# One-hot compares of two fields in one instruction, in a recommendation tower on one core

## The edit

The ring holds two units; a unit is a pair of fields with all 8 chunks. One compare covers one chunk of both fields of a pair (128 x 2 x 256), or of the one field left over where the count is odd. The signal comes from the last compare of four, without a drain. A unit's half is made when TensorE has used that half of the last field of the unit two places back. The ids are loaded in parts of 4 and 5 fields instead of 5 and 5. At most 4 halves of a unit are made ahead, two before the grams. Blocks 4 to 7 look up nine tables by one-hot products instead of ten, so that there are nine tables to load and split, and one field more is gathered in each of those blocks.

```diff
-ONEHOTS = (7, 9, 9, 9, 10, 10, 10, 10)
+ONEHOTS = (7, 9, 9, 9, 9, 9, 9, 9)
...
-    RING = 7
-    IDS_HALF = NO // 2
+    UNIT, RING = 2, 2
+    IDS_PARTS = (slice(0, 2 * UNIT), slice(2 * UNIT, NO))
...
+    UNITS = [-(-o // UNIT) for o in ONEHOTS]
+    UNITS_BEFORE = [sum(UNITS[:n]) for n in range(NB + 1)]
+    LAST_OF_UNIT = [(n, min(UNIT * (u + 1), ONEHOTS[n]) - 1) for n in range(NB) for u in range(UNITS[n])]
...
-        onehot = sb("onehot", [P, RING, HC, BS], F32R)
+        onehot = sb("onehot", [P, RING, UNIT, CHUNKS, BS], F32R)
...
                 for half in range(2):
-                    s = 2 * (LOOKUPS[n] + f) + half
-                    eng.wait_ge(onehot_ready, s + 1)
+                    u = UNITS_BEFORE[n] + f // UNIT
+                    eng.wait_ge(onehot_ready, 2 * u + half + 1)
                     for c in range(HC):
                         for part in (table_hi, table_lo):
-                            mm = eng.matmul(bank(use)[:, 0:BS], part[:, f, half * HC + c, :], onehot[:, s % RING, c, :],
+                            mm = eng.matmul(bank(use)[:, 0:BS], part[:, f, half * HC + c, :],
+                                            onehot[:, u % RING, f % UNIT, half * HC + c, :],
...
             def onehot_half(n, i):
-                f, half = i // 2, i % 2
-                s = 2 * LOOKUPS[n] + i
-                eng.wait_ge(ids_all_loaded[f // IDS_HALF], 16 * (n + 1))
-                if s >= RING:
-                    j, j_half = (s - RING) // 2, (s - RING) % 2
-                    if j_half:
-                        m = max(m for m in range(NB) if LOOKUPS[m] <= j)
-                        eng.wait_ge(bank_made, NUMBER["onehot", m, j - LOOKUPS[m]] + 1)
+
+                u, half = UNITS_BEFORE[n] + i // 2, i % 2
+                first, last = i // 2 * UNIT, LAST_OF_UNIT[u][1]
+                eng.wait_ge(ids_all_loaded[0 if last < IDS_PARTS[0].stop else 1], 16 * (n + 1))
+                if u >= RING:
+                    m, f = LAST_OF_UNIT[u - RING]
+                    if half:
+                        eng.wait_ge(bank_made, NUMBER["onehot", m, f] + 1)
                     else:
-                        eng.wait_ge(onehot_half_used, j + 1)
-                for c in range(HC):
-                    eng.tensor_scalar(onehot[:, s % RING, c, :], ids_all[:, f, :],
-                                      row_number[:, half * HC + c:half * HC + c + 1], None, ALU.is_equal)
-                eng.drain().then_inc(onehot_ready, 1)
+                        eng.wait_ge(onehot_half_used, LOOKUPS[m] + f + 1)
+                for c in range(half * HC, (half + 1) * HC):
+                    mm = eng.tensor_scalar(onehot[:, u % RING, 0:last + 1 - first, c, :], ids_all[:, first:last + 1, :],
+                                           row_number[:, c:c + 1], None, ALU.is_equal)
+                mm.then_inc(onehot_ready, 1)
...
                     for k in range(max(TG[n] - early, ONEHOTS[n])):
-                        for i in (2 * k + ahead, 2 * k + 1 + ahead):
-                            if i < 2 * ONEHOTS[n]:
-                                onehot_half(n, i)
+                        if k + ahead < 2 * UNITS[n]:
+                            onehot_half(n, k + ahead)
...
-                    for i in range(3):
+                    for i in range(2):
                         onehot_half(n + 1, ahead)
...
-                    if not last_block(n) and ahead < RING:
+                    if not last_block(n) and ahead < 2 * RING:
                         onehot_half(n + 1, ahead)
```

More of the change, by code:

```diff
@@ L236, in load_ids @@
             def load_ids(n, k):
-                part = slice(k * IDS_HALF, (k + 1) * IDS_HALF)
+                part = IDS_PARTS[k]
                 eng.dma_start(ids_all[:, part, :].rearrange("p f b -> p (f b)"),
-                              ids_t[n:n + 1, k * IDS_HALF * BS:(k + 1) * IDS_HALF * BS].broadcast_to([P, IDS_HALF * BS]))\
-                   .then_inc(ids_all_loaded[k], 16)
+                              ids_t[n:n + 1, part.start * BS:part.stop * BS]
+                              .broadcast_to([P, (part.stop - part.start) * BS])).then_inc(ids_all_loaded[k], 16)
             def load_unit(f):
@@ L271, in _ @@
             for n in range(NB - 1):
-                eng.wait_ge(onehot_ready, 2 * (LOOKUPS[n] + IDS_HALF))
+                eng.wait_ge(onehot_ready, 2 * (UNITS_BEFORE[n] + IDS_PARTS[0].stop // UNIT))
                 load_ids(n + 1, 0)
-                eng.wait_ge(onehot_ready, 2 * LOOKUPS[n + 1])
+                eng.wait_ge(onehot_ready, 2 * UNITS_BEFORE[n + 1])
                 load_ids(n + 1, 1)
@@ L674, in _ @@
                         if k < ONEHOTS[n]:
-                            onehot_half(0, 2 * k)
-                            onehot_half(0, 2 * k + 1)
+                            if k % UNIT == 0:
+                                onehot_half(0, k)
+                                onehot_half(0, k + 1)
                             split_low(k)
```

## The computation

```python
e = jnp.stack([tbl_0[ids[:, 0]], ..., tbl_25[ids[:, 25]]], axis=1)   # 2048 x 26 x 128
T = jnp.concatenate([dense[:, None, :], e], axis=1)                  # 27 vectors a sample
Z = jnp.einsum('bnd,bmd->bnm', T, T)
z = Z[:, iu0, iu1]                                                   # 351 pairs above the diagonal
h = jnp.concatenate([z, r_dense], axis=1)
h = jnp.maximum(h @ W_top1 + b_top1, 0.0)
h = jnp.maximum(h @ W_top2 + b_top2, 0.0)
y = h @ W_top3
```

## Where the time went without the edit

| what | value |
|---|---|
| time, median of three (range) | 432.79 us (431.19 to 432.79) |
| time of the profiled execution | 428.58 us |
| its span | 426.8 us |
| TensorE busy | 383.9 us, 90% of the span |
| VectorE busy | 257.6 us, 60% |
| of it, 592 compares (L604) | 177.5 us, 361 ns each |
| ScalarE busy | 180.4 us, 42% |
| GpSimd busy | 278.7 us, 65% |
| of it, 268 gathers (L316) | 270.9 us, 1011 ns each |
| idle before gathers, with nothing waited for | 80.4 us over 264 gathers |
| chain that ended last: TensorE, VectorE, VectorE's queue | 41%, 16%, 8% |

### One profiled run, no edit

One profiled execution on the slowest core, in us unless ns is written; L12 is line 12 of the kernel. 1 busy time (PEld: TensorE's weight loads), 2 busy tenths in 40 slices (PEclk: granted clock), 3 DMA queues, 4 the chain that ended last, 5 costly groups with the idle time before them and its releaser, 6 DMA issues.

```text
span 426.8 us, 8326 instructions
## 1 busy us (share of the span) xinstructions
PE 383.9 (90%) x3004; PEld 363.6 (85%) x3004; DVE 257.6 (60%) x767; ACT 180.4 (42%) x391; POOL 278.7 (65%) x283
## 2 busy tenths in 40 slices
PE   0967758999999999999999999999999999999966
PEld 0957758889898999999897999989898998989955
DVE  4995772885368553867278563885368572871320
ACT  2532444535263445425343446325263354435522
POOL 6777777777777787777777777777777376000320
PEclk9988879999999999999999999999999999999989
DMA  7973533352224322441323322432323213000110
GB/s 248 320 241 118 147 107 98 82 165 53 71 67 119 114 57 71 130 118 45 83 72 110 114 61 74 132 112 52 80 65 116 88 50 81 18 2 2 20 19 1
DMA packets 22740, 39.73 MB, mean 93 GB/s; under 512 B 7156, under 2 KB 14542, under 8 KB 22700
## 3 DMA queue, kind: packets, MB, share of 16 engines
q0 software_dynamic: 9280, 17.77, 16.9%
q1 hardware_dynamic: 13420, 21.43, 15.3%
HBM read 36.07 MB, written 0.01 MB: 85 GB/s over the span
## 4 chain that ended last, share of the span: by engine, by line
PE 41%; DVE 16%; SPq 11%; DVEq 8%; issue 8%; DMA 7%; POOL 5%; ACT 4%; ACTq 0%
PE gram_ps L365 17%; DVE onehot L604 15%; SPq L222 11%; PE layer L351 7%; DVEq L606 7%; POOL rows L316 4%; PE layer L382 4%; PE turned L338 4%; PE layer L384 4%; PE layer L383 4%; DMA pairs<-gram 3%; ACT gram L513 3%; DMA rows<-in_table,gather_ids 1%; DMA h<-in_tables 1%; DMA h<-in_w 1%
## 5 line engine op out<-in xcount | busy, mean ns | idle before, releaser
L316 POOL DMA_INDIRECT rows<-in_table,gather_ids x268 | 270.9, 1011 | 89.0 <-issue 80.4
L604 DVE TENSOR_SCALAR onehot<-ids_all,row_number 128x256 fp32r<-128x256 int32 x592 | 177.5, 361 | 20.8 <-issue 14.9
L351 PE MATMUL layer<-onehot,table_hi 128*128 128x256 f32 x592 | 152.5, 296 | 21.7 <-DVE table_lo L662 11.1
L351 PE MATMUL layer<-onehot,table_lo 128*128 128x256 f32 x592 | 146.4, 285 | 0.0
L351 PEld LDWEIGHTS layer<-onehot,table_hi 128*128 128x128 f32 x592 | 114.3, 193 | 29.8 <-issue 23.1
L365 PE MATMUL gram_ps<-fieldsT 128*122 128x104 f32 x1024 | 122.6, 276 | 8.8 <-DVE fieldsT L614 4.6
L365 PEld LDWEIGHTS gram_ps<-fieldsT 128*122 128x122 f32 x1024 | 118.3, 193 | 13.7 <-issue 7.8
L351 PEld LDWEIGHTS layer<-onehot,table_lo 128*128 128x128 f32 x592 | 114.7, 194 | 0.0
L485 ACT ACTIVATE fieldsT<-layer 128x256 f32<-128x256 f32 x74 | 46.9, 634 | 90.7 <-PE layer L351 87.0
L513 ACT ACTIVATE gram<-gram_ps 26x208 f32<-26x208 f32 x180 | 60.5, 336 | 55.9 <-PE gram_ps L365 31.0
L657 DVE COPY gram<-gram_ps 26x208 f32<-26x208 f32 x60 | 21.1, 360 | 86.5 <-PE gram_ps L365 53.7
(11 more groups left out here) (40 smaller groups left out, 191.1 us busy)
## 6 DMA issues: line engine op xcount, KB each, us to landing
ids_all<-in_ids_t SPq DMA_DIRECT2D x16, 640.0 KB, 4.2
rows<-in_table,gather_ids POOLq DMA_INDIRECT x268, 2.7
gram<-in_tables SPq DMA_DIRECT2D x7, 512.0 KB, 6.8
h<-in_tables SPq DMA_DIRECT2D x3, 512.0 KB, 3.8
denseT<-in_dense SPq DMA_DIRECT2D x8, 128.0 KB, 2.6
h<-in_w SPq DMA_DIRECT2D x4, 256.0 KB, 3.6
pairs<-gram SPq DMA_DIRECT2D x15, 39.0 KB
w_sb<-in_w SPq DMA_DIRECT2D x1, 512.0 KB
```

The lines of the kernel that those rows point to most:

```text
L316: eng.indirect_dma_start(rows[:, h, f, :], None, gather_tables[f], bass.IndirectOffsetOnAxis(ap=gather_ids[:, n * TB + h, f:f + 1], axis=0))\
L351: mm = eng.matmul(bank(use)[:, 0:BS], part[:, f, half * HC + c, :], onehot[:, s % RING, c, :], start=(half == 0 and c == 0 and part is tab ...
L604: eng.tensor_scalar(onehot[:, s % RING, c, :], ids_all[:, f, :], row_number[:, half * HC + c:half * HC + c + 1], None, ALU.is_equal)
```

## A guess before measuring

TensorE was taken to bound the steady blocks, VectorE to pace the one-hot stage. Most of 11 us of stall, 6.7 from tables and about 2 in block 0 made 20 us; less 3, the forecast was 416 us, 8 in 10 between 409 and 425.

## On the chip

The kernel now needs 2.9% less time.

| what | before | after |
|---|---|---|
| time, median of the runs side by side (range) | 431.99 us (428.78 to 432.79) | 419.02 us (416.60 to 420.94) |
| ratio after / before, 95% interval | | 0.9711 (0.9635 to 0.9786) |
| span of the profiled execution | 426.8 us | 419.3 us |
| TensorE busy | 383.9 us | 373.4 us |
| VectorE busy | 257.6 us | 205.1 us |

The change made the kernel 13 us faster, 2.9%. The profiled execution after is the slowest of its four runs (420.94 us); the one before, at 428.58 us, lies just under the fastest of its four (428.78). So the two traces differ by 7.5 us only, and differences between stages are read from them, not the total.

What follows compares the result with a forecast made beforehand.

Steps and rivals of the forecast that it cites:

- TensorE's hidden stall: One-hot stage: TensorE waits for VectorE's compares, 11 us in all; wide compares without drains should bring most of it back.
- the 2 us at the start: Block 0: shorter compares and one table split less should give about 2 us.
- the tables' term: Blocks 4 to 7: four tables leave the one-hot side, 1.89 us each less 0.22 for two added transposes, 6.7 us.
- the drains dropped as a plain gain: VectorE's one-hot compares: wide ones without drains make a pair take some 4.3 us instead of 5.3.
- GpSimd's block: Four blocks rise from 32 to 34 gathers: at about 1.31 us each, 44.6 us, close to TensorE's 45.5.
- the coarser step of whole pairs: One-hot stage: pairs are a coarser step than before, a cost within the 3 us taken off.
- The rival to slower: One-hot stage: TensorE waits at every pair for its second half, 37 us, ending about 451 us; chance of slower 0.06.

## Afterwards

### Why the number held, and which step of the sum did not

The forecast was 416 us between 409 and 425, and 419.02 us was measured. The number held; the sum behind it was right in one half and wrong in the other, and that it came out so near is in part luck: the tables brought 10.9 us where 6.7 were set for them, and the wide compares, in this kernel, nothing of the 11 us of TensorE's hidden stall and the 2 us at the start that they were to bring back.

**The main cause of the gain is one line of the diff: nine one-hot tables instead of ten in blocks 4 to 7.** The kernel before with that line alone changed (and its ids loaded in parts of 4 and 5) took 418.85 us, ratio 0.9719 (0.9669 to 0.9768), against 0.9711 (0.9635 to 0.9786) for the whole change. The wide compares, the ring of pairs and the missing drains together added nothing that is clear of the noise.

**Right: the tables' term, once a part of the stall goes with it.** I gave 6.7 us for four tables' products less eight transposes. The stall of the one-hot stage, TensorE waiting for VectorE's compares, I had read as 2.0 us with ten tables and 1.0 us with nine, but I put all of it down to the compares; 1.0 us of it in each of those four blocks goes with the tables, which makes 10.7 us. Alone the tables took 10.9 us off (429.73 to 418.85).

**Right in kind, but not in this kernel: the stall.** VectorE did set the pace of the one-hot stage, and wide compares did end that: VectorE left the chain of waits, and six tables' products run through in 11.11 us. With GpSimd relieved on both sides (28 of 276 gathers left out) and the drains kept, the compares and the ring took the nine-table kernel from 417.44 to 407.57 us, 9.9 us; the rest of the stall was 7 us, and I had hoped for 2 us in block 0.

**Wrong: the drains dropped as a plain gain.** I counted the drain after every four compares as time won when it goes. But it broke VectorE's compares off, and a gather of GpSimd that is caught under compares stands still until they end. With wide compares and no drains a gather takes 1069 ns in the mean, against 1014 with the narrow compares and drains on the same 276 gathers: 15 us more of GpSimd. Drains put back into the changed kernel, and nothing else, gave 413.69 us, 5.3 us faster and 5.2 us under the nine tables alone. The drains taken out of the narrow compares made 449.09 us out of 418.85, with single gathers of 12 us. Against the nine tables alone, the changed kernel won 2.6 us over six steady blocks and lost 3.3 us at the start.

The page "SBUF — State Buffer" of the Trainium skill, section "Who interferes with whom", says that a `tensor_scalar` can run in a mode that takes the port pair which VectorE shares with GpSimd, and that the other engine then fully blocks. The trace agrees in part: one gather, 4.00 us long, ended 0.13 us after eight compares that it had met. That a gather can be kept waiting over a whole run of compares, past the ends of the single instructions, and that drains shorten this, the runs show; why many gathers pass under compares at 0.95 us they leave open.

**Mis-sized: GpSimd's block.** I set 44.6 us of GpSimd a block (34 gathers at 1.31 us, the gap before each included) against 45.5 us of TensorE, so TensorE stayed the bound. Measured, TensorE alone needs 44.87 us a block, while over six steady blocks of the changed kernel GpSimd's gathers and gaps fill 275.5 of 276.15 us, so 45.9 of 46.03 us a block. The order of the two is reversed, and GpSimd makes 53% of the chain of waits. Its lead is used up: the last gather begins 38.4 us before the end, and 38.7 us both with the drains put back and with narrow compares without drains, as near as it came in any run; it began 66.4 us before the end in the old kernel and 53.3 us with nine tables alone. I took off 3 us for this and for the coarser step of whole pairs together; with drains and 28 gathers fewer the kernel went from 419.02 to 407.57 us, 11.5 us. A second error pointed the other way: I put a wide compare at twice a narrow one, 0.53 us; it takes 0.40.

**The rival to slower did not come.** I feared that TensorE would wait at each pair for the second half. It does not: VectorE waits 21.3 us for TensorE instead. Block 0, where I hoped for 2 us, became longer: the first layer product of block 1 starts at 97.38 us instead of 92.45 (94.11 with nine tables alone). Up to there GpSimd has no lead, and longer gathers are felt at once: TensorE waits 20.0 us for gathered rows, 8.3 us with nine tables alone.

### What to carry to other kernels

An engine off the chain may be off it only by its lead: GpSimd filled its blocks before the change too (36.04 us of 35 gathers and 0.30 us before each, in 46.40), but its last gather began 66.4 us ahead of the kernel's end, and now 38.4. What makes its work longer decides what a faster neighbour is worth. Before gaps, drains or signals are taken out of a stream of VectorE instructions, look at what another engine does in those gaps, and compare the mean duration of its instructions before and after. When edits come together, run the smallest one alone first: here it was the whole result.

### What the runs showed of the hardware

A compare of 512 columns from SBUF to SBUF takes 0.40 us back to back, one of 256 columns 0.26: 256 more columns cost 0.14 us, 1.8 in a nanosecond, and by these two points the rest, about 0.12 us, is a fixed price (an estimate). The page "VectorE: DVE Perf Modes" of the Trainium skill, section "Mode 2×_2P", gives two results a cycle for such an operation. At the 0.96 GHz that the same page states for VectorE this would be 1.9 in a nanosecond, an estimate; the slope agrees.

GpSimd's gather of 128 rows has a floor of 0.94 us and 0.30 us between two, whatever the kernel. Above that floor the time goes with what VectorE runs: means of 1011 and 1014 ns with narrow compares and drains, 1042 with wide compares and drains, 1069 with wide ones and none, 1176 with narrow ones and none. In the changed kernel the 107 gathers that met a compare in their first 0.94 us lasted 1.25 us in the mean, the other 169 0.96 us. The worst case is the one in which VectorE waits least, 6.4 us before all its compares: one gather stood for 11.96 us there, while VectorE ran compares and two other operations without a gap. In the changed kernel VectorE's waits for TensorE, 21.3 us, may have stood in for the drains; no run tests that.
